# Cross-attention block: the first two chunks opened by hand, their stages interleaved

## What was changed

Phases 0 and 1 leave the common functions and are written out. Between the first chunk's maxima the second chunk is normalised, turned and projected. The first two pairs of both chunks get their maxima by an added matmul with the turned maxima, not by DMA. The second chunk's scores go through banks C and D, one bank to a step, beside the first chunk's exponentials. The first chunk's output is divided and projected, and its up projection starts, within the second chunk's exponentials; the third chunk is opened behind four up tiles. Columns of Wq and Wk are interleaved beforehand by ScalarE, so that queries and keys are stacked by one DMA for each half or set. Most fillers go. The loop keeps its order.

```diff
+            def first_pairs(core):
+
+                pe.wait_ge(q_stack_loaded[0], upto(core, Q_DMAS * 16, Q_DMAS * 16))
+                if core[1] == 0:
+                    pe.wait_ge(S["k_stack_ready"], core[0] + 1)
+                for g in range(SENT):
+                    for e in range(2):
+                        half = slice(HALF * e, HALF * e + HALF)
+                        pe.matmul(PAIR[g][0:NK, e, :], k_stack[half, slot(g), :], q_stack[half, slot(g), :],
+                                  start=True, stop=False, tile_position=(HALF * e, 0), skip_group_check=True)
+                pe.wait_ge(S["mt_ready"], upto(core, 1, 1))
+                for g in range(SENT):
+                    for e in range(2):
+                        r = NP * e + g
+                        last = pe.matmul(PAIR[g][0:NK, e, :], ident[0:H, r:r + 1].broadcast_to([H, NK]), neg_max_t,
+                                         start=False, stop=True, skip_group_check=True)
+                    last.then_inc(S["st_ps"], 1)
...
+            def scores_by_bank(c, q, t):
+
+                n = KT * q + t
+                if n == 0:
+                    pe.wait_ge(S["q_lo_ready"], upto(c, KT, KT))
+                else:
+                    pe.wait_ge(S["max_half_ready"], n)
+                half_scores(CD_BANKS[0], q, t, 0).then_inc(S["s_half_ps"], 1)
+                if n > 0:
+                    pe.wait_ge(S["max_ready"], upto(c, QT * KT, n))
+                half_scores(CD_BANKS[1], q, t, 1).then_inc(S["s_ps"], 1)
...
+            scores(FIRST, 0, True, (0,))
+            pe.wait_ge(S["kd_lo_ready"], KT)
+            turn_x(SECOND, CD_BANKS, 0)
+            scores(FIRST, 0, True, (1,))
+            turn_x(SECOND, CD_BANKS, 1)
+            scores(FIRST, 1, True, (0,))
+            project_v(0, BANK["A"])
+            scores(FIRST, 1, True, (1,))
+            project_v(1, BANK["B"])
+            scores(FIRST, 2, True, (0,))
+            scores(FIRST, 2, True, (1,))
+            project_q(SECOND, CD_BANKS, (0,), (0, 1))
+            scores(FIRST, 3, True, (0,))
+            project_q(SECOND, CD_BANKS, (0,), (2,))
+            scores(FIRST, 3, True, (1,))
+            project_q(SECOND, CD_BANKS, (1,), (0,))
+            pe.wait_ge(S["v_ready"], 2)
+            turn_max(FIRST, BANK["B"])
+            project_q(SECOND, CD_BANKS, (1,), (1, 2))
+
+            first_pairs(FIRST)
+            scores_by_bank(SECOND, 0, 0)
+            project_v(2, BANK["A"])
+            pair_scores(FIRST, 2)
+            scores_by_bank(SECOND, 0, 1)
+            project_v(3, BANK["B"])
+            pair_scores(FIRST, 3)
+            pe.wait_ge(S["v_ready"], 3)
+            values(FIRST, 0)
+            scores_by_bank(SECOND, 1, 0)
+            pair_scores(FIRST, 4)
+            scores_by_bank(SECOND, 1, 1)
+            pair_scores(FIRST, 5)
+            pe.wait_ge(S["v_ready"], 4)
+            values(FIRST, 1)
+            scores_by_bank(SECOND, 2, 0)
+            pair_scores(FIRST, 6)
+            scores_by_bank(SECOND, 2, 1)
+            pair_scores(FIRST, 7)
+            values(FIRST, 2)
+            scores_by_bank(SECOND, 3, 0)
+            scores_by_bank(SECOND, 3, 1)
+            values(FIRST, 3)
+            turn_max(SECOND, BANK["C"])
+
+            pe.wait_ge(S["exp_ready"], upto(FIRST, NP, NP))
+            first_pairs(SECOND)
+            pe.wait_ge(S["o_raw_ready"], upto(FIRST, QT, QT))
+            turn_o(0)
+            turn_o(1)
+            pair_scores(SECOND, 2)
+            turn_o(2)
+            turn_o(3)
+            pair_scores(SECOND, 3)
+            pe.wait_ge(S["o_nat_ready"], 2)
+            values(SECOND, 0)
+            pe.wait_ge(S["o_nat_ready"], QT)
+            for k in range(KT):
+                for q in range(QT):
+                    last = turn(CD_BANKS[k][:, q * P:(q + 1) * P], o_nat[:, q, k * P:(k + 1) * P])
+                last.then_inc(S["at_ps"], 1)
+            pair_scores(SECOND, 4)
+            pair_scores(SECOND, 5)
+            values(SECOND, 1)
+            pe.wait_ge(S["wo_lo_ready"], 1)
+            project_o(FIRST, CD_BANKS, (0,))
+            pair_scores(SECOND, 6)
+            project_o(FIRST, CD_BANKS, (1,))
+            pair_scores(SECOND, 7)
+            values(SECOND, 2)
+            turn_x2(FIRST, CD_BANKS)
+            values(SECOND, 3)
+            for f in range(4):
+                up_tile(FIRST, f)
+            pe.wait_ge(S["exp_ready"], upto(SECOND, NP, NP))
+            turn_x(THIRD, TURNED, 0)
+            turn_x(THIRD, TURNED, 1)
+            up_tile(FIRST, 4)
+            project_q(THIRD, PROJ)
+            up_tile(FIRST, 5)
+            scores(THIRD, 0, True)
+            up_tile(FIRST, 6)
+            scores(THIRD, 1, True)
+            up_tile(FIRST, 7)
+            scores(THIRD, 2, True)
+            scores(THIRD, 3, True)
+            keep_busy(BANK["A"], 6)
+            turn_max(THIRD, TURNED[0])
...
-                if second(core):
-                    keep_busy(BANK["D"], 10)
-                    pair_scores(2)
-                    pair_scores(3)
-                    values(core, 0)
-                    pair_scores(4)
-                    pair_scores(5)
-                    up_tile(FIRST, 0)
-                    values(core, 1)
-                    pair_scores(6)
-                    pair_scores(7)
-                    up_tile(FIRST, 1)
-                    values(core, 2)
...
+            def find_max_by_bank(c, q, t):
+
+                n = KT * q + t
+                heads = neg_max[:, q, :].rearrange("p (a h) -> p a h", a=2)
+                for a, (ready, done, count) in enumerate(((S["s_half_ps"], S["max_half_ready"], n + 1),
+                                                          (S["s_ps"], S["max_ready"], upto(c, QT * KT, n + 1)))):
+                    dve.wait_ge(ready, count)
+                    dve.tensor_reduce(heads[:, a, QPT * t:QPT * t + QPT],
+                                      CD_BANKS[a][:, 0:HPT // 2 * NK].rearrange("p (h k) -> p h k", k=NK),
+                                      AX.X, ALU.max, negate=True).then_inc(done, 1)
+
...
+            for t in range(KT):
+                queries_lo(SECOND, CD_BANKS, t)
+            find_max_by_bank(SECOND, 0, 0)
+            find_max_by_bank(SECOND, 0, 1)
+            find_max_by_bank(SECOND, 1, 0)
+            save_o(FIRST, 0)
+            find_max_by_bank(SECOND, 1, 1)
+            find_max_by_bank(SECOND, 2, 0)
+            save_o(FIRST, 1)
+            find_max_by_bank(SECOND, 2, 1)
+            find_max_by_bank(SECOND, 3, 0)
+            find_max_by_bank(SECOND, 3, 1)
+            turned_max(SECOND, BANK["C"])
+            for q in range(QT):
+                divide_o(q)
+            save_o(SECOND, 0)
+            o_lo(FIRST, 0)
+            o_lo(FIRST, 1)
+            save_o(SECOND, 1)
+            add_o(FIRST, CD_BANKS)
+            save_o(SECOND, 2)
+            x2_lo(FIRST, CD_BANKS)
+            stats_of(THIRD)
+            mean_var(THIRD)
+            save_o(SECOND, 3)
+            invert_sums(SECOND, 0)
+            dve.wait_ge(S["at_ps"], KT)
+            normalise(THIRD)
+            for k in range(KT):
+                turned_lo(THIRD, TURNED, k)
+            invert_sums(SECOND, 1)
+            for t in range(KT):
+                queries_lo(THIRD, PROJ, t)
+            find_max(THIRD, 0)
+            scale_o(SECOND, 0)
+            find_max(THIRD, 1)
+            split_h(FIRST, 0)
+            find_max(THIRD, 2)
+            o_lo(SECOND, 0)
+            find_max(THIRD, 3)
+            turned_max(THIRD, TURNED[0])
+            scale_o(SECOND, 1)
+            o_lo(SECOND, 1)
+            split_h(FIRST, 1)
 
...
+            def interleave(ready, cols, raw):
+                for k in range(KT):
+                    act.activation(interleaved(cols[:, k, :], "j", "g"), interleaved(raw[:, k, 0:D], "g", "j"), ACT.Copy
+                                   ).then_inc(S[ready], 1)
...
+            queries_hi(FIRST, AB_BANKS)
+            turned_hi(SECOND, CD_BANKS)
+            cast(wo, wo_raw, "wo")
+            projected_v(0)
             act.wait_ge(S["v_set"], 1)
+            act.wait_ge(S["v_ready"], 1)
             place_values(0)
+            projected_v(1)
+            cast(w2, w2_raw, "w2")
+            for t in range(KT):
+                act.wait_ge(q_stack_loaded[t], 16 * Q_DMAS)
+                act.wait_ge(S["s_ps"], (QT - 1) * KT + t + 1)
+                queries_hi(SECOND, CD_BANKS, (t,))
+
+            act.wait_ge(S["wq_cols_ready"], KT)
+            for g in range(NP):
+                if g == PTR - 1:
+                    act.wait_ge(S["wo_lo_ready"], 1)
+                exps(FIRST, g)
+                if g in (1, 2):
+                    projected_v(g + 1)
+            act.wait_ge(S["o_raw_ready"], upto(FIRST, QT, 2))
+            for j in (2, 3):
+                act.wait_ge(S["pv_ps"], upto(FIRST, QT, j + 1))
```

(221 more changed lines are left out.)

403 lines of the change are left out of this document (170 added, 233 removed).

## The computation

```python
q = layernorm(q_x, ln_q_g, ln_q_b) @ Wq.T
kv = layernorm(kv_x, ln_kv_g, ln_kv_b) @ Wkv.T
# 16 heads of 16
attn = softmax(einsum('bhqd,bhkd->bhqk', q, k) * scale)
out = einsum('bhqk,bhkd->bhqd', attn, v)
x = q_x + out @ Wo.T + bo
x = x + silu(x @ W1.T + b1) @ W2.T + b2
```

## Where the time went without the edit

| | |
|---|---|
| time, median of 3 (range) | 369.81 us (368.11 to 371.71) |
| time of the profiled execution | 368.89 us |
| its span | 367.1 us |
| TensorE busy | 349.7 us (95%) |
| VectorE, ScalarE, GpSimd busy | 240.5, 172.9, 79.6 us |
| TensorE in the stretch 50 to 60 us | 8.49 of 10 us |
| VectorE in 30 to 40, 40 to 50 us | 2.88, 7.59 of 10 us |
| ScalarE in 30 to 40, 40 to 50 us | 7.91, 1.98 of 10 us |
| granted clock of TensorE | 1.00 in every stretch up to 330 us, 0.98 in the last |
| chain that ended last, by engine | PE 84%, DVE 8%, DMA 4%, ACT 2% |

### Its profile

One profiled execution on the slowest core, in us unless ns is written; L12 is line 12 of the kernel. 1 busy time (PEld: TensorE's weight loads), 2 busy tenths in 40 slices (PEclk: granted clock), 3 DMA queues, 4 the chain that ended last, 5 costly groups with the idle time before them and its releaser, 6 DMA issues.

```text
span 367.1 us, 6189 instructions
## 1 busy us (share of the span) xinstructions
PE 349.7 (95%) x2270; PEld 272.2 (74%) x2270; DVE 240.5 (66%) x415; ACT 172.9 (47%) x224; POOL 79.6 (22%) x71
## 2 busy tenths in 40 slices
PE   7979979899999999999999999999999999979996
PEld 7755456388758895788768886789768875769896
DVE  4893585578856894588665894788657863383441
ACT  2576416554556355643565536645554454521320
POOL 7489200810060003500150005300150020002000
PEclk9999999999999999999999999999999999999999
DMA  7871331156105730364124720462225501420101
GB/s 251 291 208 52 86 88 60 50 102 152 59 33 124 157 96 27 107 117 119 58 87 99 167 60 30 115 133 81 73 94 115 135 3 50 106 29 2 57 2 57
DMA packets 25749, 34.25 MB, mean 93 GB/s; under 512 B 6091, under 2 KB 15103, under 8 KB 25471
## 3 DMA queue, kind: packets, MB, share of 16 engines
q1 hardware_dynamic: 24432, 31.95, 33.6%
q10 hardware_dynamic: 1039, 1.37, 1.1%
q0 software_dynamic: 256, 0.63, 0.6%
HBM read 7.93 MB, written 4.19 MB: 33 GB/s over the span
## 4 chain that ended last, share of the span: by engine, by line
PE 84%; DVE 8%; DMA 4%; ACT 2%; issue 1%; SPq 0%; DVEq 0%; ACTq 0%
PE ps L976 25%; PE ps L915 23%; PE ps L929 9%; PE ps L944 6%; PE ps L831 5%; PE ps L1006 5%; PE ps L805 5%; PE ps L845 4%; DMA x<-in_x 3%; DVE neg_max L606 2%; PE ps L854 1%; DVE xt_lo L696 1%; DVE h_lo L661 1%; ACT probs L510 1%; DVE xt_lo L593 1%
## 5 line engine op out<-in xcount | busy, mean ns | idle before, releaser
L510 ACT ACTIVATE probs<-ps 77x1024 f32<-77x1024 f32 x64 | 61.8, 1016 | 60.1 <-PE ps L1006 59.9
L976 PE MATMUL ps<-w_hi,h_hi 128*128 128x256 f32 x256 | 75.9, 296 | 2.5 <-DVE h_lo L661 2.2
L976 PE MATMUL ps<-w_hi,h_lo 128*128 128x256 f32 x256 | 72.2, 282 | 0.0
L976 PE MATMUL ps<-w_lo,h_hi 128*128 128x256 f32 x256 | 72.1, 282 | 0.0
L530 ACT ACTIVATE h_full<-ps,par 128x512 f32<-128x512 f32 x64 | 43.5, 688 | 48.8 <-PE ps L915 48.7
L976 PEld LDWEIGHTS ps<-w_hi,h_hi 128*128 128x128 f32 x256 | 48.3, 189 | 20.9 <-issue 15.9
L606 DVE TENSOR_REDUCE neg_max<-ps 128x8 fp32r<-128x616 f32 x64 | 48.0, 794 | 10.0 <-PE ps L845 9.9
L976 PEld LDWEIGHTS ps<-w_lo,h_hi 128*128 128x128 f32 x256 | 48.3, 189 | 0.1
L976 PEld LDWEIGHTS ps<-w_hi,h_lo 128*128 128x128 f32 x256 | 48.3, 189 | 0.0
L915 PE MATMUL ps<-x2t_hi,w_hi 128*128 128x512 f32 x128 | 40.9, 400 | 0.7 <-ACT h_full L530 0.7
L355 POOL TENSOR_TENSOR var_eps<-mv,eps 128x4 f32<-128x4 f32 x8 | 1.8, 221 | 183.2 <-DVE mv L582 183.2
(11 more groups left out here) (96 smaller groups left out, 517.6 us busy)
## 6 DMA issues: line engine op xcount, KB each, us to landing
q_stack<-qt_hi SPq DMA_DIRECT2D x64, 128.0 KB, 2.8
x<-in_x SPq DMA_DIRECT2D x8, 512.0 KB, 3.4
q_stack<-qt_lo SPq DMA_DIRECT2D x32, 128.0 KB, 2.6
out<-x SPq DMA_DIRECT2D x7, 512.0 KB, 2.9
h_full<-o_raw SPq DMA_DIRECT2D x14, 128.0 KB, 2.6
h_lo<-o_raw SPq DMA_DIRECT2D x14, 128.0 KB, 2.6
h_full<-max_inv SPq DMA_DIRECT2D x7, 256.0 KB, 4.3
h_lo<-max_inv SPq DMA_DIRECT2D x7, 256.0 KB, 4.7
```

The costliest lines, as they stand in the source:

```text
L510: act.activation(probs[0:NK, g % PTR, :, :], PAIR[g % 2][0:NK], ACT.Exp, scale=SCALE).then_inc(S["exp_ready"], 1)
L976: last = pe.matmul(BANK[CD[s]][:, q * D:(q + 1) * D], h[a][:, f, (2 * s + q) * P:(2 * s + q + 1) * P], w2[w][:, f, :], start=(f == 0 and q ...
```

## Expected

The opening was taken as bound by a chain between engines, none full; second chunk's exponentials 17 us earlier, then 36 us to the loop instead of 29, made 10 us less: 360 us, range 353.5 to 366.

## On the chip

About level: a run takes 0.46% less time than it did.

| | before | after |
|---|---|---|
| median of 20 runs (range) | 370.07 us (368.11 to 371.97) | 369.22 us (366.55 to 372.67) |
| ratio, 95% interval | | 0.9954 (0.9935 to 0.9973) |
| profiled execution, its span | 368.89, 367.1 us | 366.58, 364.8 us |
| second chunk's first exponential starts | 57.99 us | 45.77 us |
| the third chunk's maxima are turned, the loop starts | 86.95 us | 84.50 us |

The kernel is faster by 0.5%, 1.7 us by the ratio (the medians lie 0.85 us apart); 10 us were forecast. Runs of either kernel spread by 3 to 4 us with the mean granted clock that they record (1.00 to 0.99), which the last two experiments take up, and the slow run of 372.67 us, at 0.976, does not enter the ratio.

A forecast was written before the change was run, and what follows sets the result against it.

The forecast's parts named there:

- a chain of waits in which no engine is full: Opening, to the third chunk's turned maxima: each chunk goes through its stages almost alone, so folding them saves 10 us.
- the 77 us forecast: Opening's end: the third chunk's maxima stand turned, and the loop starts, at about 77 us instead of 86.95.
- the forecast's sum: Opening: second chunk's exponentials 17 us earlier, then 36 us of work and waits instead of 29; 10 us less in all.
- The start of the exponentials: First chunk: maxima turned near 28.7 us, matmuls replace a DMA (0.63 and 1.54 us off), exponentials begin near 29.5.
- The second chunk's exponentials: Opening's middle: maxima (about 6 us) run beside the first chunk's exponentials, so these start near 41 instead of 57.99 us.
- What is given back: Second chunk's exponentials to loop: 36 us instead of 29, from 13.5 to the up projection, 17.5 of work, 5 of waits.
- Waits for VectorE at the opening's end: Before the loop: some 5 us of waits for VectorE, which has 6 us of maxima and splits there.
- The counter-case: 29 to 55 us: idle TensorE's clock falls, some 20 us of matmuls double, about 379 us; slower by over 1%: 0.05.

The follow-up runs named there:

- the last two experiments: The changed kernel run again unchanged, 367.84 us median of 8; then with twenty more filler transposes at the opening's end, 368.61 us median of 12.

## Review

### Why the prediction was wrong

The forecast was 360 us with a range of 353.5 to 366, 10 us faster; measured were 369.22 us against 370.07 us before, a ratio of 0.9954.

**Main cause.** The step that failed was to read the opening as a chain of waits in which no engine is full, so that its stages could be folded together. Between the first chunk's turned maxima and the loop TensorE is nearly full of matmuls that the change keeps. The time TensorE is shown waiting there is 5.1 us before and 5.3 us after. It did lose 4.9 us of filler transposes and 2.5 us of query projection to an earlier stretch, but it gained 2.3 us of matmuls that add the maxima and 2.6 us of longer score and pair steps; the forecast's sum did not hold the longer steps. The loop starts at 84.50 instead of 86.95 us: 2.45 us, not 10. Without fillers TensorE is busy for 50.0 us between 28 us and the loop, so even with no wait at all the loop would start at 78 us by this estimate, already behind the 77 us forecast. Doubling the first chunk's value matmuls showed how full the middle is: 3.4 us of matmuls more made the stretch 3.4 us longer.

**The start of the exponentials, forecast near 29.5 us: nearly right.** The turned maxima were ready at the time forecast, 28.6 us, and the 0.63 and 1.54 us of issue and DMA left the chain. Four matmuls of the maxima (1.08 us) took their place, so the first exponential started at 30.22 instead of 31.10 us.

**The second chunk's exponentials, forecast near 41 us: wrong, 45.77.** This is the term with the largest error, 4.8 us. It was sized by ScalarE, eight exponentials of 0.97 us and two copies, with VectorE's maxima beside them; TensorE's matmuls were not added up. The engine that sets the pace is TensorE, busy in 15.6 of the 16.27 us from the first matmul that adds a maximum to these exponentials, in periods of about 3.1 us for two exponentials: two pair steps of 0.39, values of about 1.0 and the score steps, with one reduction of 0.49 us in the chain. ScalarE waits about 1 us in each. Cutting the second chunk's reductions to two keys of 77 shortened the stretch by 1.3 us only, so VectorE's reductions are the smaller part of the 4.8 us.

**What is given back, forecast as 36 us to the loop: 38.7.** That the moved work would cost something was right. The exponentials began 12.2 us earlier and the loop 2.45 us, so 9.8 us went back, where 7 were forecast. The way to the up projection took 15.2 us instead of 13.5, and from there 23.6 instead of 22.5. In this last part TensorE was busy for 19.6 us, where 17.5 were counted, and idle for 4.0, where 5 us of waits were. What lengthened the way to the up projection was not taken apart by a run.

**Waits for VectorE at the opening's end: the mechanism was right.** With four up tiles run ahead of the third chunk, too little TensorE work is left beside its maxima, two splits and scalings. In the chain VectorE stands from 75 to 84 us, and TensorE waits 2.9 us for the maxima there; before, it was not shown waiting between 76 us and the loop. Cutting those maxima to two keys started the loop at 81.74 us, 2.8 us earlier, and brought 365.34 us: this new wait costs 2.8 us.

**The counter-case, a fall of the granted clock: right in kind, wrong in place and size.** It was put at 29 to 55 us, with 20 us of matmuls at twice their time. The clock stayed at 1.00 there; it fell there, to 0.50 from 42 to 58 us, in these runs only when the second chunk's scores and maxima were put behind the first chunk's attention. In the changed kernel it fell to 0.50 at the start of the loop, behind the waits for the third chunk's maxima, in one of two profiled runs; 13 of 20 runs recorded the mean clock of 0.99 that this one had. In it the loop's first 24 matmuls took 4.22 us and the turn ahead of them 0.59, against 3.00 and 0.41 us: 1.4 us, more than half of what the opening had gained. A second fall, at the kernel's end, cost 1.5 us: there 36 matmuls took 6.04 instead of 4.52 us. With sixteen more fillers in the wait at the opening's end, and four behind it, the clock stayed full at the loop's start and the 24 matmuls took 3.03 us. The Trainium skill tells in TensorE: Matmul & The Clock Gate, under HAM oscillation, of a kernel whose waits for DMA return TensorE to the lower clock. The trace agrees in kind, with 0.50 right behind the waits; but the longest single wait here is 1.94 us, shorter than the waits told of there, and the measurement decides.

Runs at a full clock (0.999 or 1.00) compare best: 366.4 to 366.7 us after, 368.35 to 369.41 before, 1.7 to 3.0 us less. The forecast of 10 us was wrong without any drop.

### What to carry to other kernels

Before folding stages together, add up the work of the busiest engine over the whole stretch, fillers left out: its waits and its fillers, less the work that the new order adds, are the most that can be won. An early milestone (here 12.2 us) says little when the moved work then stands in front of the next one. Price matmuls in place of a DMA and smaller steps in the same sum. When TensorE's work is run ahead, look for the stage that loses its company: it may wait (here 2.9 us), and at its end the clock may fall, as it did here in some runs.

### What the runs showed of the hardware

The granted clock fell behind waits that were short and broken up: in the changed kernel TensorE was busy 0.56 and 1.20 us of the two stretches of 2 us ahead of the fall, its longest single wait being 1.9 us. The same waits do not always bring it: in another run of the same kernel TensorE was busy 0.55 and 1.21 us there, and the clock stayed at 1.00. With the second chunk's maxima put behind the first chunk's attention, busy stretches of 1.61, 1.53 and 1.56 of 2 us came ahead of about 16 us at half clock, with no wait over 0.5 us shown there, and the kernel took 377.36 us. Such shares do not always bring it either: in the kernel before, 1.28 and 1.53 of 2 us from 52 to 56 us left the clock at 1.00. What decides was not found. Of the two levels, 0.50 is 1.2 and 1.00 is 2.4 GHz.

A busy share of 95% of TensorE stood in both profiles, although between 28 us and the loop the one before held 4.9 us more of fillers. The Trainium skill warns in Perfetto Trace Analysis, under Identifying the Most-Contended Engine, that the busy share of matmuls is a poor measure of how near TensorE is to its limit. The trace agrees: fillers count as busy, and the times of single matmuls overlap: a group of eight value matmuls stands with 0.99 us in the chain and 605 ns for each one.

The change of activation from exponential to SiLU shows first as one table load of 1.28 us, at 62.67 us, now in the chain ahead of the third up tile (before, at 72.07 us, it was outside the chain); the Trainium skill gives 1283 ns in ScalarE: Activation LUTs, under What ACT_TABLE_LOAD costs, and the trace agrees.
